# Large SBUF tiles moved to multiples of 2048 bytes within the partition, in a gated graph network

## The chip, the cores and the metric

The kernel runs on 1 core of one Trainium2 chip. The metric is the device time of one execution in microseconds (us); lower is better. The time of a kernel is the median of several executions. One further execution was taken by the hardware profiler, and its records are the profile and the trace of this document.

## The reference, cut to what matters

Sixteen graphs of 512 nodes with 256 features each share one adjacency matrix and one set of gate weights. After a layer norm and a ReLU, three gated steps update the hidden state:

```python
h = jnp.maximum(_layernorm(x, axis=-1), 0.0)
for _ in range(3):
    a_in  = jnp.einsum('nm,bmd->bnd', adj, h)
    a_out = jnp.einsum('nm,bmd->bnd', adj, h)          # the same matrix
    av = jnp.concatenate([a_in, a_out], axis=-1)
    z = jax.nn.sigmoid(_lin(av, w3_w, w3_b) + _lin(h, u3_w, u3_b))
    r = jax.nn.sigmoid(_lin(av, w4_w, w4_b) + _lin(h, u3_w, u3_b))
    hv = jnp.tanh(_lin(av, w5_w, w5_b) + _lin(r * h, u5_w, u5_b))
    h = (1.0 - z) * h + z * hv
return x + h
```

All inputs and outputs are float32.

## The kernel before

Each float32 operand of a product is split into a rounded high part and a remainder (`_hi`, `_lo`, type fp32r), and a product is made of three matmuls: high by high, high by low, low by high (`products`, line 341; the matmul is line 345). Since the two aggregates are equal, the halves of w3, w4 and w5 are summed once (`sum_halves`, line 323).

The sixteen graphs are taken in eight pairs. A pair has six slots (`UNITS`, three steps for each of two graphs, alternating), so there are 48 slots. In one slot TensorE runs, in this order, 84 matmuls of 128x128 weights by 512 moving columns:

- `candidate_end` (line 395): 12 with the weights `u5T`, moving `rh_hi`, `rh_lo`, for the slot before.
- `aggregate` (line 401): 24 with blocks of `hn_hi`, `hn_lo` as weights, moving rows of `adjT_hi`, `adjT_lo`.
- `hidden_part` (line 426): 12 with `u3T`, moving `hf_hi`, `hf_lo`.
- `slot` (line 442): 12 each with `w4T`, `w3T` and `w5T`, moving `a_hi`, `a_lo`.

In a row "bank<-a_hi,w4T_hi" of the trace the first name behind the arrow is the moving operand and the second the weights. ScalarE (line 486 on) evicts PSUM banks, makes the high parts and evaluates sigmoid and tanh; VectorE (line 595 on) makes the low parts, the gates' products, the new state, statistics and 32x32 transposes. The DMAs, all but the five of the biases on SyncE's queue (line 210 on), load the inputs, carry the state through two buffers in HBM (`hop`, `hop_to_features`) and store the outputs. GpSimd computes the reciprocal deviations. Every engine has a fixed list of instructions and waits on semaphores; nothing is scheduled at run time.

The tiles in SBUF are allocated one behind the other in the order of their declarations, lines 36 to 72 (`sb`, line 29). The first of them, `ident`, begins at byte 16512 of each partition, which is 8 x 2048 + 128. It has 512 bytes per partition, so the next, `adj_rows`, begins 640 bytes past a multiple of 2048. Every tile behind it has 2048, 4096 or 8192 bytes up to `u5T_lo`, so all of these begin at remainder 640. Then come three small tiles (`bias_rows`, `bias_cols`, `gate_bias`), after which `x_in0` begins at byte 79072, remainder 1248; the tiles from there to `cand` have 4096 bytes each and so the same remainder. A row of 512 float32 numbers is 2048 bytes long.

Of the kernel before, what the change touches and what calls it, by code (L numbers as in the profile page):

```python
# [11 lines left out]
P = 128  # L12
# [8 lines left out]
def gated_graph_network(nc, x, adj, w3_w, w3_b, u3_w, u3_b, w4_w, w4_b, w5_w, w5_b, u5_w, u5_b, out):  # L21
    B, N, D = x.shape
    M = N // P
    C = D // P
# [3 lines left out]
    with ctx:  # L28
        def sb(name, shape, dt=F32):
            return ctx.enter_context(nc.sbuf_tensor(name, shape, dt))  # L30
# [3 lines left out]


        ident = sb("ident", [P, P])
        adj_rows = sb("adj_rows", [P, M, N])
        adjT_hi, adjT_lo = sb("adjT_hi", [P, M, N], F32R), sb("adjT_lo", [P, M, N], F32R)
        w_rows = {n: sb(f"{n}_rows", [P, C, 2 * D]) for n in ("w4", "w3", "w5")}
        w_rows |= {n: sb(f"{n}_rows", [P, C, D]) for n in ("u3", "u5")}  # L40
        wT_hi = {n: sb(f"{n}T_hi", [P, C, D], F32R) for n in w_rows}
        wT_lo = {n: sb(f"{n}T_lo", [P, C, D], F32R) for n in w_rows}
        bias_rows = sb("bias_rows", [5 * C, P])
        bias_cols = sb("bias_cols", [P, 5, C])
        gate_bias = sb("gate_bias", [P, 3, C])
        x_in = [sb(f"x_in{s}", [P, M, D]) for s in range(SETS)]
        x_out = [sb(f"x_out{s}", [P, M, D]) for s in range(SETS)]
        h_first = [sb(f"h_first{s}", [P, M, D]) for s in range(SETS)]
# [15 lines left out]
        rh_hi, rh_lo = sb("rh_hi", [P, C, N], F32R), sb("rh_lo", [P, C, N], F32R)  # L64
        keep = sb("keep", [P, C, N])
        cand = sb("cand", [P, C, N])
        stats = sb("stats", [P, M, 6])
        mean_var = [sb(f"mean_var{s}", [P, M, 2]) for s in range(SETS)]
        var_eps = sb("var_eps", [P, M])
# [729 lines left out]
```

## Time and profile before

| | |
|---|---|
| time, median of 3 runs | 965.81 us (965.79 to 966.36) |
| profiled execution, its own time | 965.75 us |
| profiled execution, span from first to last instruction | 964.0 us |
| TensorE matmul busy | 952.2 us (99% of the span) |
| TensorE weight load busy | 765.8 us (79%) |
| VectorE busy | 705.2 us (73%) |
| ScalarE busy | 491.8 us (51%) |
| GpSimd busy | 30.2 us (3%) |
| mean granted TensorE clock | 0.999 of full speed |

PE stands for TensorE's matmuls, PEld for its weight loads, DVE for VectorE, ACT for ScalarE, POOL for GpSimd, SP for SyncE. Matmuls are pipelined, so the duration of one is longer than the distance from its start to the start of the next; it is that distance, here called the pitch, that adds up to the time. A line of the kernel is written L345.

### The profile page before, as it was taken

What the parts mean: (1) busy time and instruction counts of PE and PEld (TensorE: products, weight loads), DVE (VectorE), ACT (ScalarE), POOL (GpSimd) and SP (SyncE); (2) the same over time, 40 slices, a digit from 0 to 9 for tenths busy, and PEclk for the clock granted to TensorE, in tenths of its full rate; (3) what the DMA queues carried; (4) which work ended last, traced back from release to release, by engine and by line L of the source; (5) the groups of instructions that cost most, each with busy time, mean ns of one, the idle gap of its engine ahead of it and who ended that gap; (6) DMA issues with size and microseconds to landing.
All of it is one profiled execution on the core that took longest, in us unless ns stands there. A gap on an engine that the chain in (4) does not pass through costs nothing.

```text
span 964.0 us, 11934 instructions
## 1 busy us (share of the span) xinstructions
PE 952.2 (99%) x4085; PEld 765.8 (79%) x4085; DVE 705.2 (73%) x1227; ACT 491.8 (51%) x813; POOL 30.2 (3%) x42
## 2 busy tenths in 40 slices
PE   7999999999999999999999999999999999999997
PEld 6888888888888888888888888888888888888886
DVE  6677877678676787767877678766887578865765
ACT  4654456444555456444555455444554455545543
POOL 3000000000000000000000010000000000000000
PEclk9999999999999999999999999999999999999999
DMA  5221342213322133232332323323233222331112
GB/s 218 88 88 44 110 153 87 87 55 119 131 87 87 69 127 109 87 109 69 105 122 73 124 72 100 127 78 109 87 109 125 74 84 87 126 119 60 45 44 87
DMA packets 54162, 93.53 MB, mean 97 GB/s; under 512 B 5882, under 2 KB 39172, under 8 KB 54020
## 3 DMA queue, kind: packets, MB, share of 16 engines
q1 hardware_dynamic: 54128, 93.35, 28.6%
q8 instruction: 8, 0.13, 0.1%
q14 instruction: 6, 0.05, 0.0%
q10 hardware_dynamic: 20, 0.01, 0.0%
HBM read 44.05 MB, written 40.89 MB: 88 GB/s over the span
## 4 chain that ended last, share of the span: by engine, by line
PE 99%; DMA 1%; DVE 0%; ACT 0%; issue 0%; SPq 0%; DVEq 0%
PE bank L345 98%; DMA adj_rows<-in_adj 1%; PE bank L379 0%; PE bank L391 0%; PE bank L358 0%; DVE h_last L677 0%; DVE cand L675 0%; DVE x_out L683 0%; ACT cand L590 0%; PE bank L366 0%; SPq L215 0%; PE bank L451 0%; DVEq L674 0%
## 5 line engine op out<-in xcount | busy, mean ns | idle before, releaser
L734 DVE TENSOR_TENSOR rh<-r_buf,hf 128x512 f32<-128x512 f32 x96 | 66.1, 689 | 142.6 <-ACT r_buf L553 141.8
L345 PE MATMUL bank<-adjT_hi,hn_hi 128*128 128x512 f32 x384 | 152.7, 398 | 0.0
L345 PE MATMUL bank<-adjT_lo,hn_hi 128*128 128x512 f32 x384 | 152.2, 396 | 0.0
L345 PE MATMUL bank<-adjT_hi,hn_lo 128*128 128x512 f32 x384 | 152.1, 396 | 0.0
L578 ACT ACTIVATE cand<-bank,gate_bias 128x512 f32<-128x512 f32 x94 | 64.5, 688 | 111.6 <-PE bank L345 111.6
L493 ACT ACTIVATE a_hi<-bank 128x512 fp32r<-128x512 f32 x96 | 56.9, 593 | 119.0 <-PE bank L345 119.0
L601 DVE TENSOR_TENSOR a_lo<-bank,a_hi 128x512 fp32r<-128x512 f32 x96 | 65.7, 685 | 55.3 <-ACT a_hi L493 55.3
L553 ACT ACTIVATE r_buf<-bank,gate_bias 128x512 f32<-128x512 f32 x96 | 66.1, 689 | 72.7 <-PE bank L345 72.7
L493 ACT ACTIVATE u_kept<-bank 128x512 f32<-128x512 f32 x96 | 57.4, 597 | 77.7 <-PE bank L345 77.7
L690 DVE TENSOR_TENSOR cand<-z_buf,cand 128x512 f32<-128x512 f32 x94 | 63.0, 671 | 34.3 <-ACT cand L578 32.8
L345 PEld LDWEIGHTS bank<-adjT_hi,hn_hi 128*128 128x128 f32 x384 | 72.4, 189 | 17.9 <-issue 0.3
L345 PEld LDWEIGHTS bank<-adjT_hi,hn_lo 128*128 128x128 f32 x384 | 72.4, 189 | 17.8
L345 PEld LDWEIGHTS bank<-adjT_lo,hn_hi 128*128 128x128 f32 x384 | 72.3, 188 | 17.4
L345 PE MATMUL bank<-a_lo,w4T_hi 128*128 128x512 f32 x192 | 76.6, 399 | 0.0
L345 PE MATMUL bank<-a_lo,w3T_hi 128*128 128x512 f32 x192 | 76.6, 399 | 0.0
L345 PE MATMUL bank<-a_lo,w5T_hi 128*128 128x512 f32 x192 | 76.6, 399 | 0.0
L345 PE MATMUL bank<-rh_lo,u5T_hi 128*128 128x512 f32 x192 | 76.6, 399 | 0.0
L345 PE MATMUL bank<-hf_hi,u3T_hi 128*128 128x512 f32 x192 | 76.3, 397 | 0.0
L345 PE MATMUL bank<-hf_lo,u3T_hi 128*128 128x512 f32 x192 | 76.3, 397 | 0.0
L345 PE MATMUL bank<-a_hi,w3T_hi 128*128 128x512 f32 x192 | 75.8, 395 | 0.0
L345 PE MATMUL bank<-hf_hi,u3T_lo 128*128 128x512 f32 x192 | 75.7, 394 | 0.0
L345 PE MATMUL bank<-a_hi,w5T_hi 128*128 128x512 f32 x192 | 75.7, 394 | 0.0
(88 smaller groups left out, 1853.9 us busy)
## 6 DMA issues: line engine op xcount, KB each, us to landing
h_bounce<-h_blocks SPq DMA_DIRECT2D x47, 512.0 KB, 2.6
h_nodes<-h_bounce SPq DMA_DIRECT2D x188, 128.0 KB, 3.0
x_in<-in_x SPq DMA_DIRECT2D x16, 512.0 KB, 4.4
x_out<-x_in SPq DMA_DIRECT2D x16, 512.0 KB, 2.9
f_bounce<-f_blocks SPq DMA_DIRECT2D x15, 512.0 KB, 2.6
f_feats<-f_bounce SPq DMA_DIRECT2D x60, 128.0 KB, 3.0
out<-x_out SPq DMA_DIRECT2D x14, 512.0 KB, 2.8
w_rows<-in_L_gnn_w_w SPq DMA_DIRECT2D x3, 512.0 KB, 8.4
```

The lines of the kernel that those rows point to most:

```text
L345: last = pe.matmul(dst[:, :], w, m, start=start and i == 0, stop=stop and i == len(passes) - 1, skip_group_check=onto)
L493: return act.activation(dst, src, ACT.Copy)
L553: act.activation(r_buf[:, c, :], u_r[c][:, :], ACT.Sigmoid, bias=gate_bias[:, 0, c:c + 1]).then_inc(r_ready, 1)
L578: act.activation(cand[:, c, :], cand_ps[c][:, :], ACT.Tanh, bias=gate_bias[:, 2, c:c + 1]).then_inc(cand_ready, 1)
L601: return dve.tensor_tensor(dst, src, f32(hi), ALU.subtract)
L690: dve.tensor_tensor(cand[:, c, :], z_buf[:, c, :], cand[:, c, :], ALU.mult).then_inc(zc_ready, 1)
L734: dve.tensor_tensor(rh[:, c, :], r_buf[:, c, :], hf[s][:, c, :], ALU.mult).then_inc(rh_ready, 1)
```

## The change

A tile `to_boundary` of 352 float32 numbers (1408 bytes) that nothing reads or writes is declared behind `ident`, and the three small bias tiles are declared behind `cand` instead of ahead of `x_in`. No instruction, wait, queue or transfer is added, removed or reordered; what differs is the address of nearly every operand in SBUF.

```diff
         ident = sb("ident", [P, P])
+        to_boundary = sb("to_boundary", [P, 352])
         adj_rows = sb("adj_rows", [P, M, N])
...
         wT_lo = {n: sb(f"{n}T_lo", [P, C, D], F32R) for n in w_rows}
-        bias_rows = sb("bias_rows", [5 * C, P])
-        bias_cols = sb("bias_cols", [P, 5, C])
-        gate_bias = sb("gate_bias", [P, 3, C])
         x_in = [sb(f"x_in{s}", [P, M, D]) for s in range(SETS)]
...
         cand = sb("cand", [P, C, N])
+        bias_rows = sb("bias_rows", [5 * C, P])
+        bias_cols = sb("bias_cols", [P, 5, C])
+        gate_bias = sb("gate_bias", [P, 3, C])
         stats = sb("stats", [P, M, 6])
```

## Rows read from the trace of the kernel before

**Rows 1.** The page, busy time: us, share of the span, instructions.

```profile
span 964.0 us, 11934 instructions
PE 952.2 (99%) x4085; PEld 765.8 (79%) x4085; DVE 705.2 (73%) x1227; ACT 491.8 (51%) x813; POOL 30.2 (3%) x42
```

**Rows 2.** The page, granted TensorE clock in 40 slices, tenths of full speed.

```profile
PEclk9999999999999999999999999999999999999999
```

**Rows 3.** Chain of waits in order of time: start us, us, what.

```profile
1.20 5.49 DMA adj_rows<-in_adj
...
26.71 929.46 PE bank L345 x3978
956.17 0.02 issue
```

**Rows 4.** Groups by line: operation, count | busy us, mean ns | idle before.

```profile
L345 PE MATMUL bank<-adjT_hi,hn_hi 128*128 128x512 f32 x384 | 152.7, 398 | 0.0
...
L345 PE MATMUL bank<-a_lo,w4T_hi 128*128 128x512 f32 x192 | 76.6, 399 | 0.0
```

**Rows 5.** Waits: who waited for whom, us in total, times, longest.

```profile
DVE rh L734 <- ACT r_buf L553: 141.8, 80, 3.6
ACT a_hi L493 <- PE bank L345: 119.0, 63, 2.2
ACT cand L578 <- PE bank L345: 111.6, 92, 2.2
```

**Rows 6.** Timeline of PE, one slot at the parts' borders: start us, us, operation.

```profile
309.71 0.40 PE L345 MATMUL bank<-adjT_hi,hn_hi 128*128 128x512 f32 x1
...
315.33 0.40 PE L345 MATMUL bank<-hf_hi,u3T_hi 128*128 128x512 f32 x1
...
318.14 0.39 PE L345 MATMUL bank<-a_hi,w4T_hi 128*128 128x512 f32 x1
...
329.34 0.40 PE L345 MATMUL bank<-adjT_hi,hn_hi 128*128 128x512 f32 x1
```

**Rows 7.** Timeline of PE, the four weight blocks of w4 in that slot.

```profile
318.84 0.39 PE L345 MATMUL bank<-a_hi,w4T_hi 128*128 128x512 f32 x1
...
319.54 0.39 PE L345 MATMUL bank<-a_hi,w4T_hi 128*128 128x512 f32 x1
...
320.24 0.39 PE L345 MATMUL bank<-a_hi,w4T_hi 128*128 128x512 f32 x1
...
320.94 0.39 PE L345 MATMUL bank<-a_hi,w3T_hi 128*128 128x512 f32 x1
```

**Rows 8.** Timeline of PE, transposes by ident early in the execution.

```profile
15.34 0.60 PE L391 MATMUL bank<-ident,u_rows 128*128 128x128 f32 x4
15.78 0.60 PE L391 MATMUL bank<-ident,w_rows 128*128 128x128 f32 x4
```

**Rows 9.** Groups of weight loads by line: count | busy us, mean ns | idle.

```profile
L345 PEld LDWEIGHTS bank<-a_lo,w4T_hi 128*128 128x128 f32 x192 | 36.1, 188 | 8.3
...
L391 PEld LDWEIGHTS bank<-ident,u_rows 128*128 128x128 f32 x8 | 1.0, 140 | 0.3
L366 PEld LDWEIGHTS bank<-ident,h_last 128*128 128x128 f32 x8 | 0.8, 140 | 3.0 <-DVE h_last L677 3.0
```

**Rows 10.** One line's instructions, duration ns min/median/max, first and last start us.

```profile
L622 DVE TENSOR_SCALAR h_first<-x_in,mean_var,rstd x64: 403/407/414, 7.6 to 828.0; 128x256 f32<-128x256 f32 x64
```

## The prediction, made blind

> **What bounds the kernel now.** I read the busy times first. TensorE has a matmul under way for 952.2 us of a span of 964.0, VectorE for 705.2 and ScalarE for 491.8 [rows 1]. A busy TensorE is not yet a bound, so the chain of waits comes next: from 26.71 us it is one piece of 929.46 us on L345, with no other engine in it, up to 956.17 us [rows 3]. The groups by line agree: the matmuls were preceded by 0.0 us of idle time in each group [rows 4]. The list of waits shows the other side: VectorE and ScalarE wait, for 141.8 us behind a sigmoid and for 119.0 and 111.6 us behind TensorE's banks, and no wait of TensorE in that stretch appears [rows 5]. So the time is a number of matmuls times their pitch. The clock is not in question: every slice is granted 0.9 or more, which is the 2.4 GHz level [rows 2].
>
> The count is 3 groups of 384 and 15 groups of 192, of which two stand in [rows 4]: 1152 + 2880 = 4032 matmuls of 512 columns, or 48 slots of 84. One slot lasts from 309.71 to 329.34 us, 19.63 us, so the mean pitch is 19.63 / 84 = 233.7 ns [rows 6], and 4032 of them make 942 us. The other 22 us of the span are the loading and preparation ahead and the tail behind 956.17 us [rows 3]. The profiled execution took 965.75 us, 1.75 more than its span, and the median is 965.81; I take them as the same and add to the median.
>
> **What the change does, part by part.** No instruction and no wait is added or taken away, so each engine's order stays, and the only thing that can move the time is how long an instruction takes at its new addresses. `to_boundary` begins at 16512 + 512 = 17024, and 17024 + 1408 = 18432 = 9 x 2048. Behind that every large tile has a multiple of 2048 bytes, so with the small ones gone they all begin at remainder 0.
>
> *ScalarE, VectorE, GpSimd.* If their instructions became shorter, nothing would follow: they wait for TensorE [rows 5]. For VectorE a trace of before has the comparison itself. Each normalising instruction at L622 reads a quarter of `x_in` and writes the same quarter of `h_first`, 1024 bytes each, from 1248 + 1024 m. Quarters 0 and 2 cross a multiple of 2048, quarters 1 and 3 don't; all 64 lie between 403 and 414 ns [rows 10]. A crossing costs VectorE at most 11 ns of 407, under cover of TensorE. I count zero; without that cover, 1227 instructions at 11 ns would be 13 us.
>
> *DMA.* The transfers change the address of their end in SBUF. The one that the chain shows is the load of `adj_rows`, 5.49 us at the start [rows 3]. Were it 3% shorter or longer, the end would move by 0.16 us. I count zero, plus or minus 0.2 us.
>
> *TensorE.* Here each nanosecond of pitch is 4.03 us of the time. What can addresses do to it? The trace has four comparisons.
>
> First, crossings beyond 2048. Each moving row is 2048 bytes long and begins at remainder 640 or 1248, so every one of the 4032 crosses exactly one multiple of 2048. For some that is also a multiple of 4096, 8192 or 16384 (rows 0 and 1 of `a_hi` lie at 169184 and 171232, and the first crosses 83 x 2048, the second 84 x 2048 = 21 x 8192). In the three matmuls on row 0 and the three on row 1 the pitch is the same: 318.14 to 318.84 and 318.84 to 319.54, 0.70 us each [rows 6, 7].
>
> Second, weights. The four 512-byte blocks of a `w4T` tile begin at remainders 640, 1664, 1152 and 128 in the order of their use; the second crosses a multiple of 2048, the others don't. All four triples take 0.70 us [rows 6, 7]. A weight block's place among the 512-byte steps, and its crossing, cost nothing that is seen.
>
> Third, the two loops. `aggregate` moves rows at remainder 640 and loads weights at 1248 + 512 k; the w and u parts have it the other way about. 24 matmuls of `aggregate` take 315.33 - 309.71 = 5.62 us, 234.2 ns each; the 12 with `u3T` take 2.81 us, 234.2 each; the 48 from w4 to u5 take 329.34 - 318.14 = 11.20 us, 233.3 each [rows 6]. So with very different remainders the pitch differs by 0.9 ns, 0.4%. And `u3T` with `hf` has the same remainders as `w4T` with `a_hi`, yet the pitch of `aggregate`, so it is not clear that even this 0.9 ns comes from addresses.
>
> Fourth, the floor. At 2.4 GHz, 512 columns last 213.3 ns if one is taken each cycle, so by that estimate 233.7 - 213.3 = 20.4 ns of each pitch are something else. Transposes of 128 columns by `ident`, whose moving row at remainder 128 crosses nothing, follow each other in (15.78 - 15.34) / 4 = 110 ns [rows 8], 3 ns above 2 x 128 columns; but they stream another type at another rate. So the 20.4 ns could be the type's own cost, or the sharing of SBUF reads between moving rows and weights (a weight load takes 188 ns in the stream and 140 beside the transposes [rows 9]), or the one thing that all 4032 have in common here, the crossing of a 2048 boundary. No row separates these.
>
> That bounds the cost from both sides: at best the 20.4 ns go, -82 us; at worst the new common remainder makes reads collide (below). I take zero for the bulk, since the comparisons in which addresses differ show 0.0 to 0.9 ns, and nearest to the change stands the third. If the 0.9 ns is due to remainders, it goes where all remainders are equal: 36 matmuls x 48 slots x 0.9 ns = 1.6 us. I count a third of that: 965.8 - 0.6 = 965.2 us.
>
> The row says that a pitch is 233.3 to 234.2 ns [rows 6]. The Trainium skill, "TensorE: Matmul & The Clock Gate", section "Back-to-back issue gap", gives for an isolated stream N / 2.4 + 2.5 ns, 215.8 ns at 512 columns; were the change to bring the pitch there, 4032 x 17.9 ns = 72 us would go, an estimate from that page, 894 us. Against the change speaks the Trainium skill, "SBUF — State Buffer", section "Specifications (TRN2)": SBUF is read in lines of 16 bytes. By that rule a row of 2048 bytes is 128 whole lines before and after, since 640 and 1248 are multiples of 16 as well, and the time stays at 965.8 us.
>
> **The rivals.**
>
> *B, the boundary is the whole excess.* Every moving row crosses one, and only because all do does no comparison show it. Then 4032 x 20 ns = 81 us go: 885 us. Against it: crossings of larger powers of two, and those of weight blocks and of VectorE, cost nothing seen [rows 7, 10].
>
> *C, a share of the excess.* Some ns of each pitch are due to how the rows lie. Its ends are 0.9 and 20.4 ns; their middle by ratio is 4.3 ns, or 17 us: 948 us, and with 0.9 ns for all it is 962 us. For it speaks that some address-like difference exists between the loops [rows 6], against it that remainders as far apart as 640 and 1248 differ by no more.
>
> *D, slower: equal remainders collide.* A weight load starts with the matmul ahead of it. Before, the remainders of the two differ by 96 or 416 modulo 512, for all blocks; after, by 0. If reads at the same place of a 512-byte step hinder each other, the weight load, now stretched from 140 to 188 ns [rows 9], grows. It has 233.7 - 188 = 46 ns to spare, and from there on it sets the pitch. A second stretch of 48 ns would pass that by 2 to 3 ns; 4032 x 2.5 = 10 us: 976 us. I know of no row that shows a collision; none can, since before no pair has difference 0.
>
> *E, slower by little.* After the change both loops have one remainder, and the common pitch may be the higher, 234.2: 48 x 48 matmuls x 0.9 ns = 2.1 us, 967.9.
>
> *F, the change doesn't do what it says.* The addresses add up as worked out above, so this has no chance of its own.
>
> **How the numbers follow.** Forecast A, the pitch stays within 0.9 ns on the aggregate and u3 parts alone: 0.59, with its own range 963.9 to 966.6. B 0.08, C 0.18, D 0.10, E 0.05. About 0.2% (1.9 us) is what a measurement of this kernel can tell from no change. Faster by more: B and C and a hundredth of A, 0.27. Slower by more: D and E, 0.15. Within: 0.58. The range of eight in ten leaves out B, the far end of C and the upper part of D, some 0.18: from 947 to 969 us.
>
> **What would show it.** In the changed kernel's timeline, the distances 24, 12 and 48 matmuls apart tell A (5.62, 2.81, 11.20 us) from C (less in all three) and B (5.12, 2.56, 10.23). If `aggregate` falls to 5.60 and the rest stays, the 0.9 ns was one of addresses. For D the mean weight load stands above 188 ns, and the pitch with it. VectorE's L622 should stay within 403 to 414 ns, with an effect on nothing. The prediction is wrong if the pitch moves by over 0.5 ns either way; then a 2048-byte boundary or an equal remainder matters to TensorE's reads, which no comparison in this trace could show.

## The result, and the profile after

The changed kernel takes 938.06 us (median of 6, 937.9 to 938.42); the kernel before, run beside it, 965.88 us (median of 6). The ratio is 0.9712, 95% interval 0.9702 to 0.9722: 2.9% faster, where the prediction had 965.2 us and a range that ended at 947.

The page of the changed kernel, the lines that answer to [rows 1] and [rows 2]:

```profile
span 936.6 us, 11934 instructions
PE 923.3 (99%) x4085; PEld 764.5 (82%) x4085; DVE 703.5 (75%) x1227; ACT 492.6 (53%) x813; POOL 29.5 (3%) x42
...
PEclk9999999999999999999999999999999999999999
```

The same instructions, the same clock, and nearly the same busy time on every engine but one: TensorE's matmuls lost 28.9 us of it. The chain of waits (start us, us, what) says where, against [rows 3]:

```profile
26.75 0.44 PE bank L392 x4
27.19 901.72 PE bank L346 x3978
928.91 0.02 issue
928.94 0.70 ACT cand L591
```

The long piece of 3978 matmuls fell from 929.46 to 901.72 us, by 27.7. It begins 0.48 us later than before, and the tail behind it is as long as it was to 0.1 us (936.6 - 928.9 = 7.7 us, before 964.0 - 956.2 = 7.8). So the span's 27.4 us are the stream's 27.7, less the later start and with the 0.1 us of the tail. The timeline of TensorE (start us, us, operation), at the borders of one slot's parts as in [rows 6]:

```profile
301.78 0.39 PE L346 MATMUL bank<-adjT_hi,hn_hi 128*128 128x512 f32 x1
...
307.22 0.39 PE L346 MATMUL bank<-hf_hi,u3T_hi 128*128 128x512 f32 x1
...
309.94 0.39 PE L346 MATMUL bank<-a_hi,w4T_hi 128*128 128x512 f32 x1
...
320.82 0.39 PE L346 MATMUL bank<-adjT_hi,hn_hi 128*128 128x512 f32 x1
```

`aggregate` takes 5.44 us for 24 matmuls, `u3T` 2.72 for 12, w4 to u5 10.88 for 48: 226.7 ns each, in all parts alike, where it was 234.2, 234.2 and 233.3. A slot takes 19.04 us instead of 19.63, and 48 x 0.59 = 28 us is the gain. The weight loads (count | busy us, mean ns | idle before) have not become shorter; the idle time between the loads fell, in the same group of [rows 9] from 8.3 to 7.5 us:

```profile
L346 PEld LDWEIGHTS bank<-a_lo,w4T_hi 128*128 128x128 f32 x192 | 36.0, 188 | 7.5
```

And VectorE's normalising instruction (duration ns min/median/max) is what it was in [rows 10]:

```profile
L623 DVE TENSOR_SCALAR h_first<-x_in,mean_var,rstd x64: 403/407/414, 8.2 to 804.7; 128x256 f32<-128x256 f32 x64
```

### The profile page after: what moved, and what is told of

Same layout as the page of the kernel before. It is cut to its first block, busy times and chain, and to the rows that moved or that the text cites. A ratio compares the mean times of both kernels' runs of the same rounds, so it can differ in the third digit from the quotient of the medians.

```text
span 936.6 us, 11934 instructions
## 1 busy us (share of the span) xinstructions
PE 923.3 (99%) x4085; PEld 764.5 (82%) x4085; DVE 703.5 (75%) x1227; ACT 492.6 (53%) x813; POOL 29.5 (3%) x42
## 3 DMA queue, kind: packets, MB, share of 16 engines
q1 hardware_dynamic: 54128, 93.35, 27.7%
## 4 chain that ended last, share of the span: by engine, by line
PE 97%; DVE 1%; issue 1%; POOL 0%; ACT 0%; DMA 0%; POOLq 0%; DVEq 0%
PE bank L346 97%; DVE adjT_lo L602 0%; DVE hn_lo L606 0%; DVE h_last L678 0%; DVE cand L676 0%; DVE stats L611 0%; POOL w_rows L326 0%; DVE hf_lo L606 0%; POOL rstd L322 0%; PE bank L392 0%; DVE x_out L684 0%; DVE h_first L623 0%; DMA x_in<-in_x 0%; ACT cand L591 0%; ACT hn_hi L497 0%
## 5 line engine op out<-in xcount | busy, mean ns | idle before, releaser
L346 PE MATMUL bank<-adjT_hi,hn_hi 128*128 128x512 f32 x384 | 149.5, 389 | 0.8 <-DVE adjT_lo L602 0.8
L346 PE MATMUL bank<-adjT_hi,hn_lo 128*128 128x512 f32 x384 | 149.4, 389 | 0.0
L346 PE MATMUL bank<-adjT_lo,hn_hi 128*128 128x512 f32 x384 | 149.4, 389 | 0.0
L346 PE MATMUL bank<-a_hi,w3T_lo 128*128 128x512 f32 x192 | 74.7, 389 | 0.0
L346 PE MATMUL bank<-a_lo,w3T_hi 128*128 128x512 f32 x192 | 74.7, 389 | 0.0
L346 PE MATMUL bank<-a_hi,w4T_lo 128*128 128x512 f32 x192 | 74.7, 389 | 0.0
L346 PE MATMUL bank<-a_hi,w4T_hi 128*128 128x512 f32 x192 | 74.7, 389 | 0.0
L346 PE MATMUL bank<-a_lo,w4T_hi 128*128 128x512 f32 x192 | 74.7, 389 | 0.0
```

What stands on the lines that cost most here:

```text
L346: last = pe.matmul(dst[:, :], w, m, start=start and i == 0, stop=stop and i == len(passes) - 1, skip_group_check=onto)
```

## The experiments

Three theories stood at the start. *Crossing*: a moving row that straddles a multiple of 2048 bytes makes its matmul slower, that is, it pays. *Granule*: a row or a weight block that does not begin at a multiple of some smaller power of two pays. *Difference*: it is not where the operands lie that counts, but how far the weights lie from the moving rows, modulo some power of two. The diffs are against the changed kernel unless it says otherwise; 352 numbers of `to_boundary` put every large tile at remainder 0. Each time below is that of a single execution, except in the two halves of the change; for scale, 13 executions of the kernel before lay between 965.66 and 966.3 us.

### All tiles shifted together: 1024, 256 and 64 bytes

```diff
-        to_boundary = sb("to_boundary", [P, 352])
+        to_boundary = sb("to_boundary", [P, 608])   # 416 and 368 in the two others
```

> The tiles all begin at remainder 1024 instead of 0 (to_boundary is 256 numbers longer), so every moving row again crosses one multiple of 2048, in its middle, while weights and moving rows still share one remainder. Theory 'crossing' (a moving row that straddles a multiple of 2048 pays): the pitch goes back to 233 to 234 ns in every part, about 965 us. Theory 'difference' (what mattered was that weights and moving rows lay at different remainders): 226.7 ns and 938 us stay. Theory 'granule' (a row that does not begin at a multiple of some smaller power of two pays one piece more): 226.7 ns and 938 us stay if that power is 1024 or less.

> All tiles at remainder 256. Theory 'crossing': 233 to 234 ns, about 965 us. Theory 'difference': 226.7 ns, 938 us. Theory 'granule': 226.7 ns and 938 us if the power is 256 or less, 233 ns and 965 us if it is 512 or 1024; with the run at 1024 this brackets the power.

> All tiles at remainder 64. Theory 'crossing': 233 to 234 ns, about 965 us. Theory 'difference': 226.7 ns, 938 us. Theory 'granule': 226.7 ns if the power is 64 or less, 233 ns if it is 128 or more.

Measured: 938.2, 937.84 and 938.09 us, against 965.86 for the kernel before beside them. Every moving row crosses a multiple of 2048 again in all three, and nothing is lost. *Crossing* falls, and with it the multiple of 2048 in the change's own terms. *Granule* survives only with a power of 64 or less.

### Later tiles alone shifted by 32 bytes

```diff
+        past_boundary = sb("past_boundary", [P, 8])
         x_in = [sb(f"x_in{s}", [P, M, D]) for s in range(SETS)]
```

> A pad of 8 numbers ahead of x_in0: adjT and all wT tiles stay at remainder 0, everything from x_in0 on (hn, hf, a, rh) is at 32. So aggregate has moving rows at 0 and weights at 32 + 512 k, the parts with u3 to u5 have moving rows at 32 and weights at 512 k. Theories 'crossing' and 'granule', if it is the moving rows that pay: aggregate stays at 226.7 ns, the other 60 matmuls of a slot go to 233 ns; 48 x 60 x 6.7 ns = 19 us more, 957 us. If it is the weights that pay: the other way about, 48 x 24 x 6.7 = 8 us more, 946 us. Theory 'difference': both parts slow, about 965 us.

Measured: 964.63 us, nearly the whole gain gone. The timeline of TensorE in this kernel:

```profile
298.28 0.40 PE L347 MATMUL bank<-a_hi,w4T_hi 128*128 128x512 f32 x1
...
309.48 0.40 PE L347 MATMUL bank<-adjT_hi,hn_hi 128*128 128x512 f32 x1
...
317.88 0.40 PE L347 MATMUL bank<-a_hi,w4T_hi 128*128 128x512 f32 x1
```

48 matmuls from w4 to u5 take 11.20 us and the 36 of `aggregate` and u3 take 8.40: 233.3 ns in both. 32 bytes between weights and moving rows bring the loss back, in `aggregate`, where the weights are shifted, and in the other parts, where the moving rows are. *Granule* would need both kinds of operand to pay alike; *difference* expects just this.

### The two halves of the change

The first is the kernel before with the small tiles moved and no `to_boundary`, the second the kernel before with `to_boundary` and the small tiles left in place; the second diff is against the kernel before.

```diff
-        to_boundary = sb("to_boundary", [P, 352])
```

```diff
         ident = sb("ident", [P, P])
+        to_boundary = sb("to_boundary", [P, 352])
```

> The kernel before with the three small tiles moved behind cand and without to_boundary: all large tiles at remainder 640, which is a multiple of 64 but not of 256. Theory '64' (a moving row or a weight block that does not begin at a multiple of 64 bytes costs its matmul one 64-byte piece more): 226.7 ns in all parts, 938 us, so this half of the change is the whole gain. Theory 'difference': also 226.7 ns, since all remainders are equal. A theory in which the multiple of 2048 itself matters: 965 us.

> The kernel before with to_boundary and with the small tiles left where they were: adjT and wT at remainder 0, everything from x_in0 on at 608, which is 32 past a multiple of 64. Theory '64': weights of aggregate and moving rows of the other parts are off, 233 to 234 ns, about 965 us, no gain from this half. Theory 'difference': the same, since weights and moving rows differ by 608. A theory in which the multiple of 2048 matters to moving rows or weights: one of the two loops gains, 946 or 957 us.

Measured: moving the small tiles alone gives 938.01 us (median of 4), ratio 0.9711, interval 0.9695 to 0.9727; the pad alone 965.78 us (median of 10), ratio 0.9999, interval 0.9989 to 1.0009. So the half of the change that does the aligning does nothing, and the half that looks like tidying is the whole gain: it removes the 608 bytes that stood between the two groups of tiles. In the first kernel every large tile is at remainder 640:

```profile
301.31 0.39 PE L345 MATMUL bank<-adjT_hi,hn_hi 128*128 128x512 f32 x1
...
309.48 0.39 PE L345 MATMUL bank<-a_hi,w4T_hi 128*128 128x512 f32 x1
...
320.36 0.39 PE L345 MATMUL bank<-adjT_hi,hn_hi 128*128 128x512 f32 x1
```

8.17 us for 36 and 10.88 for 48 are 226.7 ns again.

### All tiles at 32, and later tiles at 64

These two part *granule* from *difference*: at 32 no operand begins at a multiple of 64 but all lie alike; at 0 and 64 every operand does but they lie apart.

```diff
-        to_boundary = sb("to_boundary", [P, 352])
+        to_boundary = sb("to_boundary", [P, 360])
```

```diff
+        past_boundary = sb("past_boundary", [P, 16])
         x_in = [sb(f"x_in{s}", [P, M, D]) for s in range(SETS)]
```

> All large tiles at remainder 32: weights and moving rows share it, and both are 32 past a multiple of 64. Theory '64': slow, 233 ns if the two extra pieces are fetched beside each other (965 us), 240 ns if one behind the other (992 us). Theory 'difference': 226.7 ns, 938 us. This run parts the two.

> A pad of 16 numbers ahead of x_in0: adjT and wT at remainder 0, hn, hf, a and rh at 64, so weights and moving rows differ by 64 and both are multiples of 64. Theory '64': 226.7 ns in all parts, 938 us. Theory 'difference': 233 ns, about 965 us.

Measured: 938.42 and 958.51 us. The timeline of the first of them:

```profile
301.71 0.39 PE L346 MATMUL bank<-adjT_hi,hn_hi 128*128 128x512 f32 x1
...
309.87 0.39 PE L346 MATMUL bank<-a_hi,w4T_hi 128*128 128x512 f32 x1
...
320.75 0.39 PE L346 MATMUL bank<-adjT_hi,hn_hi 128*128 128x512 f32 x1
```

and of the second, in which the parts from w4 on took turns between two pitches:

```profile
315.81 0.40 PE L347 MATMUL bank<-a_hi,w4T_hi 128*128 128x512 f32 x1
...
327.00 0.39 PE L347 MATMUL bank<-adjT_hi,hn_hi 128*128 128x512 f32 x1
...
335.37 0.39 PE L347 MATMUL bank<-a_hi,w4T_hi 128*128 128x512 f32 x1
...
346.35 0.39 PE L347 MATMUL bank<-adjT_hi,hn_hi 128*128 128x512 f32 x1
```

8.16 and 10.88 us in the first are 226.7 ns. In the second one slot's 48 matmuls take 11.19 us (233.1 ns) and the next slot's 10.98 (228.8). *Granule* falls, *difference* stands, though its size was missed: it expected about 965 us of the second run, 6.5 more than measured.

### Which differences, and with what period

The same pad with 32, 48, 64 and 112 numbers, for 128, 192, 256 and 448 bytes.

> From here on the theory is 'difference': a weight load reads SBUF beside the moving row of the matmul ahead of it, and the two hinder each other unless they lie at the same place of some repeating pattern of addresses; open are its period and shape. Weights of aggregate lie 128 past the remainder of its moving rows, those of the other parts 128 short of it (384 modulo 512). A period of 128: 226.7 ns in all parts, 938 us. A longer period: 229 to 234 ns, 950 to 965 us.

> Weights of aggregate 192 past, those of the other parts 320 past (modulo 512). If the loss falls off as the difference grows from 32 to 64 to 128, aggregate and the other parts come out below the pitches of differences 64 and 448 (233.3 and 231.1 ns); a period of 128 would give the pitches of 64 and 448 again, 958.5 us.

> Weights lie 256 away from the moving rows in all parts. A period of 128 or 256: 226.7 ns, 938 us. A period of 512: another pitch, one and the same in all parts but for what the loops themselves do; if that is below 226.7 ns, a kernel faster than both.

> The mirror of the run with 64: weights of aggregate 448 past, those of the other parts 64 past. If the difference alone sets the pitch, aggregate takes 231.1 ns and the others 233.3 ns (the two values change places); 48 x (24 x 231.1 + 60 x 233.3) ns and the same start and end as before give 963 us. If it is the loop that sets it, aggregate keeps 233.3 and the others 231.1, 958.5 us.

Measured: 960.65, 960.23, 937.88 and 960.3 us. With 256 the loss is gone:

```profile
301.22 0.39 PE L347 MATMUL bank<-adjT_hi,hn_hi 128*128 128x512 f32 x1
...
309.38 0.39 PE L347 MATMUL bank<-a_hi,w4T_hi 128*128 128x512 f32 x1
...
320.26 0.39 PE L347 MATMUL bank<-adjT_hi,hn_hi 128*128 128x512 f32 x1
```

With 448, which is 192 modulo 256, the timeline is

```profile
308.23 0.39 PE L347 MATMUL bank<-adjT_hi,hn_hi 128*128 128x512 f32 x1
...
313.73 0.39 PE L347 MATMUL bank<-hf_hi,u3T_hi 128*128 128x512 f32 x1
...
316.54 0.39 PE L347 MATMUL bank<-a_hi,w4T_hi 128*128 128x512 f32 x1
...
327.74 0.39 PE L347 MATMUL bank<-adjT_hi,hn_hi 128*128 128x512 f32 x1
```

5.50, 2.81 and 11.20 us for 24, 12 and 48, and the run with 192 has 5.51, 2.80 and 11.20. So the period is 256 bytes, as far as these pads reach. The run with 192 met neither of its expectations: `aggregate` fell below the 233.3 ns of the run with 64, but w4 to u5 took 233.3 ns and not less than 231.1. With the period known this fits: their difference of 320 is 64 modulo 256. The mean pitches of all runs, taken from the starts of the matmuls over 44 slots, with the difference of weights less moving row modulo 256:

| difference | aggregate, ns | w4 to u5, ns |
|---|---|---|
| 0 (six kernels: 0, 1024, 256, 64, 640 and 32 for all; and later tiles at 256) | 226.7 | 226.7 |
| 16 | not run | 229.9 |
| 32 | 233.5 | not run |
| 64 | 233.3 | 233.3 |
| 96 | 234.1 | not run |
| 128 | 232.4 | 232.5 |
| 160 | not run | 233.3 |
| 192 | 229.4 | 231.1 |
| 224 | not run | 233.3 |
| 240 | 231.5 | not run |

The kernel before stands in the rows 96 (`aggregate`) and 160 (w4 to u5). The mirror run, the one with 448, was expected to give 231.1 and 233.3 if the difference alone sets the pitch, and gave 229.4 and 233.3. The difference decides whether there is a loss, but not alone how large it is: 192 costs 1.7 ns more from w4 to u5, where 231.1 is the mean of two pitches that took turns, than in `aggregate`; and at 160, in the kernel before, the pitch is 234.2 ns in u3 and 233.3 from w4 to u5.

### One weight tile out of place

```diff
-        wT_hi = {n: sb(f"{n}T_hi", [P, C, D], F32R) for n in w_rows}
+        wT_hi = {n: sb(f"{n}T_hi", [P, C, D], F32R) for n in ("w4", "w3", "w5", "u3")}
+        off_grid = sb("off_grid", [P, 8])
+        wT_hi["u5"] = sb("u5T_hi", [P, C, D], F32R)
+        on_grid = sb("on_grid", [P, 504])
```

> The kernel after, with the one tile u5T_hi 32 bytes past the others; all else stays at remainder 0. In the u5 part a group of three matmuls takes the weights hi, hi, lo. If a weight load is hindered by the moving row of the matmul ahead of it, the distances into the two matmuls with hi weights grow to 233 ns and the one into the lo matmul stays at 226.7; if it is a matmul's own weights and own moving row, the distances from the two hi matmuls to the next one grow and the one from the lo matmul stays. Either way 8 of 12 distances grow by 6.7 ns, 48 x 53 ns = 2.6 us, 940.6 us, and the other 72 matmuls of a slot keep 226.7 ns. If other engines' reads were what collides, nothing changes, 938 us.

Measured: 942.88 us, 4.8 us over the changed kernel and not 2.6. The timeline of TensorE:

```profile
310.90 0.39 PE L349 MATMUL bank<-a_hi,w4T_hi 128*128 128x512 f32 x1
...
318.83 0.40 PE L349 MATMUL bank<-a_hi,w5T_lo 128*128 128x512 f32 x1
319.07 0.39 PE L349 MATMUL bank<-rh_hi,u5T_hi 128*128 128x512 f32 x1
...
321.85 0.40 PE L349 MATMUL bank<-adjT_hi,hn_hi 128*128 128x512 f32 x1
...
323.47 0.39 PE L349 MATMUL bank<-adjT_lo,hn_hi 128*128 128x512 f32 x1
...
324.83 0.39 PE L349 MATMUL bank<-adjT_lo,hn_hi 128*128 128x512 f32 x1
```

The loss is local: the 35 distances up to 318.83 take 7.93 us, 226.6 ns each. The first long distance is the one from the last w5 matmul into the first u5 matmul, 0.24 us here and 235 ns as the median of 44 slots. The last w5 matmul's own operands are in place. What is off is the weight load for the first u5 matmul, and that load runs beside it (weight loads: start us, us):

```profile
318.84 0.19 PEld L349 LDWEIGHTS bank<-rh_hi,u5T_hi 128*128 128x128 f32 x1
```

That speaks for the load against the moving row ahead. From there the two fine-grained patterns that were expected are both missing: all 12 u5 matmuls are slow (2.78 us, 231.7 ns on average), and so are, on average, the first 7 distances of the next `aggregate` (1.62 us, 231.4 ns), with every operand in place, before the next 6 are back at 1.36 us, 226.7 ns. A disturbance outlasts its cause.

### Tiles of the other engines, and a difference of 16

The first puts the tiles that TensorE does not read in the slots at remainder 96 and leaves the others at 0, by pairs of pads of this kind around each group:

```diff
+        off4 = sb("off4", [P, 24])
         u_kept = sb("u_kept", [P, C, N])
...
+        on4 = sb("on4", [P, 488])
         rh_hi, rh_lo = sb("rh_hi", [P, C, N], F32R), sb("rh_lo", [P, C, N], F32R)
```

The second declares `adjT` and the wT tiles with `sb16`, 16 bytes into an allocation that is 256 bytes longer, so that all other tiles stay at multiples of 256:

```diff
+        def sb16(name, shape, dt):
+            flat = sb(name, [P, shape[1] * shape[2] + 64], dt)
+            return flat[:, 4:4 + shape[1] * shape[2]].rearrange("p (a b) -> p a b", a=shape[1])
```

> The kernel after, with every tile that TensorE does not read in the 48 slots (x_in, x_out, h_first, hf, h_blocks to h_last, u_kept, r_buf, z_buf, rh, keep, cand) at remainder 96 and those that it reads left at 0. If only TensorE's own two reads matter: 226.7 ns, 938 us. If TensorE's reads collide with those and the writes of ScalarE and VectorE: up to 965 us.

> adjT_hi, adjT_lo and all wT tiles begin 16 bytes into their allocation, so weights lie 16 past the moving rows in the parts with u3 to u5 and 16 short of them in aggregate (240 modulo 256). If equal places are the only ones without loss: 229 to 234 ns in both, 950 to 965 us. If places that fall into one 32-byte piece count as equal: 226.7 ns in the other parts. Below 226.7 ns in one of them would show a placement better than that of the change.

Measured: 938.45 and 952.88 us. The tiles that only the other engines use don't matter at this one remainder; what those engines read or write in TensorE's own tiles moved with these tiles in every run and was not tried apart. A difference of 16 is not as good as none, and it shows two pitches of the same code:

```profile
314.13 0.39 PE L350 MATMUL bank<-a_hi,w4T_hi 128*128 128x512 f32 x1
...
325.01 0.39 PE L350 MATMUL bank<-adjT_hi,hn_hi 128*128 128x512 f32 x1
...
333.36 0.40 PE L350 MATMUL bank<-a_hi,w4T_hi 128*128 128x512 f32 x1
...
344.55 0.39 PE L350 MATMUL bank<-adjT_hi,hn_hi 128*128 128x512 f32 x1
```

10.88 us for one slot's 48 matmuls (226.7 ns), 11.19 for the next slot's (233.1), turn by turn through the whole execution. No placement that was tried went below 226.7 ns, so none beats the changed kernel.

## Why the prediction was wrong

*What bounds the kernel* held: the time moved by the number of matmuls times the change of their pitch, 4032 x 7.0 ns = 28 us, and by nothing else of that size.

*ScalarE, VectorE, GpSimd: zero* held. The normalising instruction kept its 403, 407 and 414 ns, and the run with those engines' tiles at 96 took 938.45 us.

*DMA: zero, plus or minus 0.2 us* can't be told this finely from one execution each. The stream began 0.48 us later after the change, and its chain at the start runs through `x_in`, the statistics and the preparation instead of `adj_rows`. But it began at 26.71 us before, at 26.71 with the small tiles moved alone and at 26.59 with all tiles at 256, two kernels with the whole gain, against 27.19 in the changed one. The chains of these two (start us, us, what):

```profile
26.71 901.74 PE bank L345 x3978
```

```profile
26.59 901.75 PE bank L346 x3978
```

So the start moves by as much without a change of pitch, and the later start is not tied to the gain; what moves it was not tried.

*TensorE: zero for the bulk* is the step that failed. Each of its four comparisons was read rightly and the sum of them wrongly. Crossings cost nothing and blocks 512 bytes apart cost nothing, which the later runs bear out; remainders 640 and 1248 gave 234.2 and 233.3 ns. But the conclusion that the bulk is zero needs a comparison in which one side is free of the thing that matters, and none of the four had one. The prediction itself wrote down the quantity, in rival D: the remainders of weights and moving rows differed by 96 or 416 modulo 512, in every one of the 4032. These are 96 and 160 modulo 256, two of the costly values of the table, and the third comparison set one against the other. A trace in which all members share a cost says nothing about what causes it, however many other comparisons come out at zero. In place of zero the term is 7.0 ns off each pitch, 27.7 us less.

*Rival D* had the right pair of reads and the wrong sign: it had equal remainders collide, at 976 us, and the runs have them as the ones without loss. Its price went by the weight load growing from 188 ns; the mean load is 188 ns at 226.7 and at 233.3 ns of pitch, so the recorded length of a load does not show the loss.

*Rival B* falls with its cause: with every row crossing a multiple of 2048 the time is 938.2 us. *Rival C*, a share of the excess due to how the rows lie, comes nearest, with a chance of 0.18, though it did not say that it is how they lie to the weights; its ends of 0.9 and 20.4 ns hold the measured 7.0, and its middle of 4.3 ns was 2.7 ns short. *Rival E* was right that one pitch would remain for both loops and wrong on which.

*The floor*: of the 20.4 ns above 213.3, 7.0 were the difference of remainders, and 226.7 - 213.3 = 13.4 remain at the best pitch of any kernel that was run. Their cause was not looked for, so it stays open.

The Trainium skill, "SBUF — State Buffer", section "Who interferes with whom", has TensorE with two independent read ports, one for the moving operand and one for weight loads, and waiting on nobody. No run shows another engine slowing it, which agrees (938.45 us with their tiles apart). Its own two reads do not behave as independent in these runs: 32 bytes between them make 964.63 us, with both moved by those 32 bytes it is 938.42. Here the measurement decides. By the rule of 16-byte lines that the prediction took from the Trainium skill, "SBUF — State Buffer", section "Specifications (TRN2)", the time would have stayed at 965.8 us; it is 938.06, so there too the measurement decides.

That the two reads meet in SBUF is inferred. Shown is that the mean pitch is 226.7 ns in the kernels in which all weights lie a multiple of 256 bytes from their moving rows, that it is 229.4 to 234.2 ns at the other differences that were run, that the other engines' own tiles at remainder 96 change nothing, and that the first long distance in the run with one tile out of place is the one during which its weights are loaded. What the 256 bytes are in the hardware stays open, as do what else sets the size of the loss, why a disturbance lasts on, and why one and the same part takes turns between two pitches.

## What to carry to other kernels

Where a kernel is bound by a stream of matmuls, look at the pitch and at the SBUF addresses of weights and moving rows: here a difference that is no multiple of 256 bytes, between all weights and moving rows, made the kernel 1.6 to 3.0% slower (952.88 to 965.88 us against 938.06). In the kernel before it came from three small tiles declared in the middle. Declaring small tiles last, so that the large ones lie whole multiples of 256 bytes apart, was enough; a common boundary was not needed. And before calling a resource irrelevant, ask whether any row of the trace is free of what it might cost.

## What was not expected of the hardware

- The period: differences of 192 and 448 bytes give the same distances (5.51, 2.80, 11.20 and 5.50, 2.81, 11.20 us), and 256 is as good as 0 (937.88 us).
- The memory of the stream: 7 matmuls with all operands in place still took 231.4 ns on average behind the 12 with a tile out of place, and at differences of 16 and 192 (the run with 64) the same 48 matmuls on the same tiles took 226.7 and 233.1 ns, and 228.8 and 233.1, in alternate slots.
- The loss is not in the recorded length of a weight load, 188 ns at either pitch. It shows in the idle time between loads (8.3 to 7.5 us in the group shown) and in the recorded length of a matmul, which went from 398 ns [rows 4] to 389 in `aggregate` (149.5 us for 384).
